# Part of the expert routing moved from the first cross attention into the first expert layer

**Profile.** The page is one execution under the profiler, slowest core; times in us unless marked ns, Lnnn a source line. Parts: engine busy times, 40 slices in busy tenths (PEclk is TensorE's granted clock), DMA queues, the critical chain, the costliest instruction groups (busy, mean ns, idle before and its releaser), DMA issues. The chain is left out here.

```text
span 1696.0 us, 28951 instructions
## 1 busy us (share of the span) xinstructions
PE 1496.9 (88%) x9966; PEld 1146.4 (68%) x9966; DVE 845.3 (50%) x2047; ACT 702.3 (41%) x1129; POOL 494.0 (29%) x502
## 2 busy tenths in 40 slices
PE   7789839999996898999999798997897699999992
PEld 4568739999996674344444264765676599999992
DVE  3768743444333765776676064545356443333332
ACT  2245414433341563366666531221574331444442
POOL 4488552222221225000000011112376243122222
PEclk9999959999999898699999999999999799999996
DMA  9691251222223969023530070000000222232234
GB/s 277 235 335 58 95 184 39 39 35 39 39 36 72 338 202 165 3 40 47 64 44 2 28 283 1 1 0 10 1 2 1 112 74 87 37 48 48 48 48 112
DMA packets 101605, 141.16 MB, mean 83 GB/s; under 512 B 11132, under 2 KB 89418, under 8 KB 99146
## 3 DMA queue, kind: packets, MB, share of 16 engines
q1 hardware_dynamic: 87162, 120.59, 25.2%
q0 software_dynamic: 14304, 18.75, 6.8%
HBM read 73.25 MB, written 66.06 MB: 82 GB/s over the span
## 5 line engine op out<-in xcount | busy, mean ns | idle before, releaser
L2619 PEld LDWEIGHTS ps<-m_rowsT,v_all 128*128 128x128 f32 x2496 | 291.8, 194 | 16.8 <-DVE m_rowsT L2735 10.2
L2619 PE MATMUL ps<-m_rowsT,v_all 128*128 128x128 f32 x2496 | 299.7, 279 | 3.8 <-DVE m_rowsT L2731 3.7
L2629 PE MATMUL ps<-experts_w,m_hid 128*128 (+1 forms) x1064 | 245.4, 379 | 2.2 <-DVE m_out L2768 1.3
L2554 POOL DMA_INDIRECT sums<-m_out,m_rows x78 | 121.1, 1552 | 412.6 <-DVE m_out L2768 220.4
L2151 ACT ACTIVATE experts_w<-ps 128x512 f32<-128x512 f32 (+1 forms) x304 | 167.8, 574 | 133.9 <-PE ps L2113 93.3
L2182 DVE TENSOR_REDUCE t_nm<-ps 128x1 f32<-128x1024 f32 (+7 forms) x176 | 177.4, 1028 | 70.4 <-PE ps L2082 68.7
L2629 PEld LDWEIGHTS ps<-experts_w,m_hid 128*128 128x128 f32 x1064 | 194.8, 190 | 25.6 <-issue 3.0
L2674 ACT ACTIVATE v_all<-experts_w 128x2048 f32 x78 | 148.3, 1903 | 22.5 <-DMA experts_w<-in_w_L 20.1
L2753 DVE TENSOR_TENSOR m_hid<-ps,m_gate 128x512 f32<-128x512 f32 x55 | 38.0, 691 | 190.5 <-ACT m_gate L2683 190.3
L2110 PE MATMUL ps<-experts_w 98*128 98x512 bf16 (+3 forms) x384 | 114.9, 333 | 6.4 <-ACT experts_w L2151 4.3
L2081 PE MATMUL ps<-experts_w 96*128 96x512 bf16 (+3 forms) x384 | 108.6, 362 | 8.5 <-POOLq L2033 4.3
(11 more groups left out here) (413 smaller groups left out, 2660.9 us busy)
## 6 DMA issues: line engine op xcount, KB each, us to landing
queue_rows<-zeros SPq DMA_DIRECT2D x16, 2080.0 KB, 19.1
experts_w<-in_w_L SPq DMA_DIRECT2D x8, 2048.0 KB, 14.3
experts_w<-in_w_L SPq DMA_DIRECT2D x9, 1536.0 KB, 14.7
m_rows<-queue_rows SPq DMA_DIRECT2D x78, 130.0 KB, 2.1
experts_w<-q_parts SPq DMA_DIRECT2D x48, 128.0 KB, 4.8
experts_w<-k_parts SPq DMA_DIRECT2D x48, 128.0 KB, 7.7
v_all<-sums SPq DMA_DIRECT2D x8, 512.0 KB, 6.8
q_parts<-d_part_q SPq DMA_DIRECT2D x4, 768.0 KB, 7.6
```

What stands on the lines that cost most here:

```text
L2554: pool.indirect_dma_start(sums, bass.IndirectOffsetOnAxis(ap=rows[:, r % NB, :].bitcast(U32)[:, D:D + 1], axis=0), out[:, (lead + r) % 3, ...
L2619: last = nc.tensor.matmul(ps[:, 2 + 2 * m + c // 4, (c % 4) * P:(c % 4 + 1) * P], entering, row, start=(k == 0), stop=(k == DC - 1))
L2629: last = nc.tensor.matmul(ps[:, 1, 0:D], hid[:, n % 2, c * P:(c + 1) * P], leaving, start=(c == 0), stop=(c == FC - 1))
```

**Timings so far.**

| what | value |
|---|---|
| time, median of 3 runs (lowest to highest) | 1705.26 us (1700.18 to 1706.48) |
| the profiled execution's own time, its span | 1697.36 us, 1696.0 us |
| TensorE busy over the span | 1496.9 us (88%) |
| 210 to 220 us: TensorE busy, granted clock | 5.39 of 10 us, 0.65 |
| 220 to 230 us | 4.72 of 10 us, 0.50 |
| 230 to 240 us | 0 of 10 us, 0.50 |
| 240 to 250 us | 2.19 of 10 us, 0.50 |
| 250 to 260 us | 8.15 of 10 us, 0.67 |
| 260 to 300 us | 40.00 of 40 us, 0.99 |
| fetch of one queued tile, issue to landing | 2.1 us (median of 78) |

**Computes.**

```python
x = layernorm(x + L0_xattn(x, ctx_1024, mask, ...))        # first cross attention
# L0_ffn: each row goes to its two best experts
logits = ln(x, router_ln_scale, router_ln_bias) @ router_w.T + router_b
probs = softmax(logits)
topw, topi = top_k(probs, 2)
topw = topw / sum(topw)
expert(e) = gelu(ln(x, ls_e, lb_e) @ W1_e.T + B1_e) @ W2_e.T + B2_e
x = layernorm(x + sum_e gate_e * expert(e))                # first expert layer
```

**Change tried.** The router's tiles get a place of their own instead of one in `experts_w`; small tiles of the cross attention and the window attention go into `experts_w`, `v_all` and the attention's weights in exchange. The load of the expert's weights that waited for the second table now waits for the masks to have been added. Choosing, counting, weighing and placing of the last group of four tiles (`NG - 1`) and the second table move into the expert layer, as do the scatters of tiles 5 to 7. The layer's constants are loaded, and the former stage's semaphores cleared, before the first fetch.

```diff
+SCATTERED = 5
@@ cross_attention
+        if first:
+            early = np.cumsum([words[1] + 2 * TB * S2, D, D, DC * B * S2, DC * B * 2 * S2, 3 * SP])
+            bv, bo, ctxT, keys, place = (spare[:, early[n]:early[n + 1]] for n in range(5))
...
-            router = router_of(alloc)
-            rT = alloc("rT", [P, 2, DC, P])
...
                 sp.wait_ge(scored.sem, T)
                 load_rest[0](sp)
+                sp.wait_ge(lessed.sem, T)
+                load_rest[1](sp)
                 sp.wait_ge(mixed.sem, T)
                 load_rest[2](sp)
-                sp.wait_ge(router.tabled.sem, 2)
-                load_rest[1](sp)
...
-                for t in range(3, TB):
+                for t in range(3, SCATTERED):
                     router.scatter(pool, t)
...
-                for g in range(NG):
+                for g in range(NG - 1):
                     if first and s == COUNT_AT[g]:
                         router.count(pe, g)
...
-                    for g in range(NG):
+                    for g in range(NG - 1):
                         if s == GAP_AT[g]:
                             router.expose_gap(act, g)
...
-                    for g in range(NG):
+                    for g in range(NG - 1):
                         if s == PLACE_AT[g]:
                             router.weigh(dve, g)
                             router.find_places(dve, g)
...
-                router.make_table(dve, 1)
@@ moe, SyncE
+            else:
+                sp.dma_start(scale[:, :, :], a["L0_ffn_expert_ln_scale"]).then_inc(loaded.sem, 16)
+                sp.dma_start(shift[:, :, :], a["L0_ffn_expert_ln_bias"]).then_inc(loaded.sem, 16)
+                sp.dma_start(b1[:, :, :], a["L0_ffn_b1"]).then_inc(loaded.sem, 16)
+                sp.dma_start(b2[:, :, :], a["L0_ffn_b2"].unsqueeze(0).broadcast_to((P, NE, D))).then_inc(loaded_b2.sem, 16)
+            sems.clear_former(sp)
...
-            for t in range(TB if first else 0, T):
+            for t in range(SCATTERED if first else 0, T):
                 router.scatter(pool, t)
@@ moe, TensorE, ScalarE, VectorE
             if first:
+                router.count(pe, NG - 1)
                 weights_loaded(pe)
                 turn(0)
...
             if first:
+                router.expose_gap(act, NG - 1)
                 weights_loaded(act)
...
             if first:
-
+                router.choose(dve, NG - 1)
...
                 nc.vector.tensor_tensor(spread[:, 1, :], spread[:, 1, :], spread[:, 0, :], ALU.mult).then_inc(spread_in.sem, 1)
+                router.weigh(dve, NG - 1)
+                router.find_places(dve, NG - 1)
                 dve.wait_ge(loaded.sem, 48)
                 take(0)
                 activate(0)
                 take(1)
+                router.make_table(dve, 1)
```

More of the change, by code:

```diff
@@ L138, in window_attention @@
         band = sb("a_band", [P, 3, KW], BF16)
-        xwT = sb("a_xwT", [P, 2, DC, GT])
-        probs = sb("a_probs", [P, 3, KW])
-        probsT = sb("a_probsT", [P, 2, KW])
+        at = B * (TB + 1) * D
+        xwT = spare[:, at:at + 2 * DC * GT].rearrange("p (m k q) -> p m k q", m=2, k=DC)
+        probs = room[:, 7 * D:10 * D].rearrange("p (s d) -> p s d", s=3)
+        probsT = room[:, 10 * D:12 * D].rearrange("p (s d) -> p s d", s=2)
         nmax, total, inv = (sb(f"a_{n}", [P, 4]) for n in ("nmax", "total", "inv"))
@@ L602, in load_weights, with cross_attention @@
         sp.dma_start(weights[:, n, :, :], a[f"L{layer}_xattn_{name}"].rearrange("(k p) n -> p k n", p=P)).then_inc(signal.sem, 16)
-def cross_attention(nc, sems, weights, weights_in, X, ident, ps, a, spare, layer, kept_moments=None, router_of=None, after=None, load_rest=None, xn=None, shared=None):
+def cross_attention(nc, sems, weights, weights_in, X, ident, ps, a, spare, layer, kept_moments=None, router=None, rT=None, after=None, load_rest=None, xn=None, shared=None):
     first = layer == 0
@@ L624, in cross_attention @@
         bqk = sb(tag + "bqk", [P, 2, DC])
-        bv = sb(tag + "bv", [S2, D])
-        bo = sb(tag + "bo", [P, D])
         own = sb(tag + "own", [P, 2])
         half = sb(tag + "half", [P, T])
-        ctxT = sb(tag + "ctxT", [P, DC, B, S2])
-        keys = sb(tag + "keys", [P, DC, B, 2, S2])
-        place = sb(tag + "place", [S2, 3 * SP])
         owner = sb(tag + "owner", [P, CH, HH])
@@ L635, in cross_attention @@
         o_all = xn
+        if first:
+            early = np.cumsum([words[1] + 2 * TB * S2, D, D, DC * B * S2, DC * B * 2 * S2, 3 * SP])
+            assert early[-1] <= words[2]
+            bv, bo, ctxT, keys, place = (spare[:, early[n]:early[n + 1]] for n in range(5))
+            bv, place = bv[0:S2, :], place[0:S2, :]
+            ctxT = ctxT.rearrange("p (k b s) -> p k b s", k=DC, b=B)
+            keys = keys.rearrange("p (k b j s) -> p k b j s", k=DC, b=B, j=2)
+        else:
+            bv, bo = sb(tag + "bv", [S2, D]), sb(tag + "bo", [P, D])
+            ctxT, keys, place = sb(tag + "ctxT", [P, DC, B, S2]), sb(tag + "keys", [P, DC, B, 2, S2]), sb(tag + "place", [S2, 3 * SP])
         vals = spare[0:S2, words[3]:words[3] + B * D].rearrange("p (b d) -> p b d", b=B) if first else sb(tag + "vals", [S2, B, D])
@@ L649, in cross_attention @@
         inv = sb(tag + "inv", [P, 2, H])
-        y = sb(tag + "y", [P, 3, D])
+        y = weights[:, :, :, :].rearrange("p w k d -> p (w k d)")[:, 0:3 * D].rearrange("p (s d) -> p s d", s=3) if first else sb(tag + "y", [P, 3, D])
         ystats, yrstd = sb(tag + "ystats", [P, 3, 6]), sb(tag + "yrstd", [P, 4])
@@ L2495, in _ @@
                 routing["load_rest"](sp)
-                sems.clear_former(sp)
+            else:
+                sp.dma_start(scale[:, :, :], a["L0_ffn_expert_ln_scale"]).then_inc(loaded.sem, 16)
[3 more added lines that the diff above has]
+            sems.clear_former(sp)
             def keep(n):
@@ L2511, in _ @@
                 router.wait_scattered(sp, 1)
[L2512 to L2520, removed]
+            for r in range(NB):
                 fetch(r)
-            if first:
-                sems.clear_former(sp)
             for n in range(max(lead - 3, 0), lead):
@@ L2899, in decoder @@
                             (("places", [P, T, K2], U32), ("tile_e", [P, QT], F32), ("expert_i", [1, QT], I32), ("row_i", [1, QT], I32))}
[L2900 to L2904, removed]
+                    routerT = rx.enter_context(nc.sbuf_tensor("routerT", [P, 2, DC, P], F32))
+                    router = Router(nc, XE, ps, scratch, route0, 0, lambda name, shape, dt=F32: rx.enter_context(nc.sbuf_tensor("route_" + name, shape, dt)),
+                                    lambda name, shape, dt=F32: kept[name], lambda name: Signal(sems, name, stages=3))
                     with nc.sbuf_tensor("x0_weights", [P, len(WEIGHTS), DC, D], F32) as weights:
@@ L2914, in decoder @@
                         sems.next_stage()
-                        cross_attention(nc, sems, weights, weights_in, X, ident, ps, a, spare, 0, moments, router_of, lambda sp: route0["clear"](sp, zeros), route0["load_one"], shared=room)
+                        cross_attention(nc, sems, weights, weights_in, X, ident, ps, a, spare, 0, moments, router, routerT, lambda sp: route0["clear"](sp, zeros), route0["load_one"], shared=room)
                     sems.next_stage()
                     hand = Handover(sems)
-                    moe(nc, sems, XE, W, v_all, ident, ps, a, scratch, route0, 0, router=made[0], moments=moments, spread=spread, hand=hand)
+                    moe(nc, sems, XE, W, v_all, ident, ps, a, scratch, route0, 0, router=router, moments=moments, spread=spread, hand=hand)
                     sems.next_stage()
```

**Estimate beforehand.** The prediction took the order of the work, no engine, to bound the kernel where the change acts. A turn 7.9 us earlier, less the table's remainder, gave 7.5; 1705.3 less 7.5 is 1697.8 us, range 1692.5 to 1704.

**Outcome.** The edit saved 0.53% of the run time.

| kernel | median (lowest to highest) | ratio to before, 95% interval |
|---|---|---|
| before, beside the changed kernel | 1700.85 us (1698.39 to 1706.48), 8 runs | |
| changed | 1690.42 us (1688.05 to 1695.97), 8 runs | 0.9947 [0.9929, 0.9965] |

The kernel became faster: by 0.53% by the ratio of the table, and by 10.4 us, 0.61%, between the two medians. The forecast was 1697.8 us, in a range of 1692.5 to 1704.

A forecast was written before the change was run, and what follows sets the result against it.

The forecast's parts named there:

- the gain: Whole change: the turn 7.9 us earlier, less the remainder of the second table, taken as 7.5 us.
- ScalarE's 20.1 us of idle time: Before the change, at the border: ScalarE waits 20.1 us for the weights that lie where the router's tiles were.
- The start of the first tile: Border to the expert layer: the first fetched tile's turn on TensorE at 238.0 us against 245.9, 7.9 us earlier.
- the six scatters left ahead of the first fetch: GpSimd, expert layer: first scatter at 226.1 us, five further pitches of 1.26 us to 232.4, landing of 2.5 to 234.9.
- The expert loop: Behind the first fetched tile: TensorE's, and should pass the earlier start on.
- The feared stretch of the scatters' landing: Strongest way to slower: second bias loading beside the scatters stretches each wait to 7.3 us; with the open table, could give 1714 us.
- The table: Second table, 5.4 us on VectorE behind the second take, beside the second expert product: under 1 us expected to show.
- the sum: Border: scatters landed at 234.9 us, about 1 for the register and 2.1 for the fetch, turn at 238.0.
- The base: Whole kernel's time before the change, 1705.3 us, from which 7.5 us were subtracted.

**Why the prediction was right in direction and too small.**

**What failed.** The way from the last logits to the first expert tile was forecast as it came. Two sizes were off: the time that the gain was taken from, 4.45 us too high, and the gain, 7.5 us forecast and 10.4 measured. Together they make the miss of 7.38 us, and the first alone put the measured time below the range.

**The main cause.** In the kernel before, the router's tiles lay where one expert's 2 MB of weights belong. The load could only start when VectorE had ended the second table, 12.3 us after the last logits, and it landed 7.9 us later. ScalarE's first copy came at 245.4 us, and the first fetch behind the load needed 7.3 us to land in place of 2.3. (The prediction put all of ScalarE's 20.1 us of idle time down to the load; the first 11.3 passed before it was issued.) With the tiles elsewhere and the load early, and all routing left in place, the distance from the last logits to the fourth expert product fell from 49.1 to 41.5 and 41.7 us in two traces. The full change brings 40.0 and 39.8 us. With the routing moved but the load at the head of the expert layer it was 43.4 us. The gains of the two halves, 7.6 and 5.6 us, don't add up to the 9.1 of both: once the routing is moved the scatters are the way to the first fetch, and a second expert product that is 1.6 us shorter than before came with either half.

**The start of the first tile was forecast right.** I put the turn of the first fetched tile (its transposition on TensorE) 7.9 us earlier, by the six scatters left ahead of the first fetch. Counted from the last logits it came 7.8 us earlier (21.80 to 14.00 us), and 8.0 in a second trace. The sixth scatter landed in 2.4 us, about the 2.5 that I took. The expert loop passed the gain on: from the fourth product to the end the kernel before took 1422.8 us and the changed one 1422.6 and 1422.9.

**The feared stretch of the scatters' landing was real, but fell on the wrong ones.** My way to a slower kernel was that the second bias, loading beside the scatters, would stretch their landing. The 1 MB of the second bias took 5.7 us to land, and the first scatter beside it 5.7 too. By the sixth, the one that the fetch waits for, it was over. With only two scatters left ahead of the fetch, the second one took 5.3 us, and the first product came 0.7 us sooner where the scatters' count gave 5.

**The table was mis-sized, against the gain.** I let under 1 us of the second table's 5.4 us show. It ran until 261.65 us, 2 us past the second product's end at 259.68, and cost 1.2 to 1.3 us: with the table made ahead of VectorE's first take (its scaling of a fetched tile), the third product followed the second by 7.35 us in place of 8.57.

**Terms that the sum lacked, for the gain.** From the turn to the first product took 2.54 us before and 1.83 after, since the layer's scales and first bias now load ahead of the fetch; with only the router's tiles moved and the load early, which leaves the constants behind the fetch, it stayed at 2.7 and 2.8. The second product took 5.46 us at a clock still rising before (0.67 granted from 250 to 260 us, 0.88 after), and 3.84 in all seven traces of the changed kernel and its variants. With one trace of the kernel before, it isn't shown that these 1.6 us belong to it in every execution. Together with 0.3 us less in the first product's interval, and less the table, the border gained 9.1 us (49.06 to 39.96), where I had 7.5.

**The base was too high.** I subtracted 7.5 us from 1705.3 us, the median of three runs, though those ran from 1700.18 to 1706.48 and the profiled execution took 1697.36. The kernel before has a median of 1701.04 us over 48 runs (8, 25 and 15 of three sessions), which is 4.2 us lower. From there my 7.5 us give 1693.5, and the range, moved by as much, goes from 1688.3 to 1699.8 and holds the measured 1690.42. The miss of 7.38 us is 4.45 us of base (1705.3 to 1700.85) and 2.93 of gain; the measured 10.4 us has an interval of about 6 to 12 us by the ratio, which holds both the 9.1 of the traces and the 7.5, so the timing alone doesn't show that 7.5 was too small.

**What stays open** is how the time splits between the halves. With only the router's tiles moved and the load early, 23 runs in two sessions have a median of 1695.95 us, 5.1 below the kernel before; the full change has 1690.64 in 14 runs, 10.4 below. So in time that half brings about half, though at the border it brings 7.6 and 7.3 of the 9.1 us. In both its traces it lost 3.8 us to a lowered clock in the second cross attention, where the change does nothing, and why is not known.

**What to carry to other kernels.**

Look at what lies in the place that a large load is meant for: tiles that live to the end of a stage keep the load, and all that is queued behind it, at the border of the next stage. When two parts of a change shorten the same stretch, don't add their gains up: here either brought more than half of the stretch's gain by itself. Take the base of a forecast from as many runs as there are, with the spread of the clock in mind, before small differences are summed.

**What the runs showed of the hardware.**

A scatter of 128 rows landed in 2.4 us when the DMA engines had little to do, in 4.8 to 6.1 us as the first or second beside a 1 MB load (four traces), and in 6.2 to 7.5 beside 3 MB. With two scatters left ahead of the fetch, the one issued at 231.10 us landed in 5.9, so at 237.0, and the next at 237.7, where the bias, issued at 231.50 and landing in 5.8, was in at 237.3. The Trainium skill ("DMA: Bandwidth & Descriptors", Queues, rings and completion order) says that each DMA engine takes turns between the queues, packet by packet. These landings, within 0.4 us of the load's, look rather like a wait for nearly all of the load; no run here shows the turns.

The same matmuls ran at different clocks in executions of the same stage: 20 matmuls in 2.56 or 4.88 us, eight in 3.67 or 6.50. The Trainium skill ("TensorE: Matmul & The Clock Gate", What's actually happening) says that the point at which the clock rises differs from run to run of one kernel; the two pairs of times agree with that, though they stand in the middle of a kernel. The 20 matmuls are part of what moved the last logits of the changed kernel from 224.88 to 231.80 us between two traces. Another part is one VectorE normalization that took 4.10 us in the later one, beside a GpSimd addition and a GpSimd subtraction, and 1.85 in the other. It took 4.06 to 4.10 us in five of the seven traces of the changed kernel and its variants, 1.85 and 1.86 in two and 1.84 in the one of the kernel before; whether the change makes the long form more frequent isn't shown.

In one trace a stage that ended behind GpSimd's scatters began its successor late: GpSimd's last scatter instruction was over at 227.71 us, the last logits were in at 227.99, and the next stage's first instruction came at 230.18. What passes in those 2.5 us wasn't tried.
